# Score products of an attention block that contract 64 and 128 rows, filled up with rows of zero, in place of 16 and 96

## The diff under test

The stacks of keys and values get 128 rows, of which 32 hold zero. The two copies of the first group lie 64 rows apart in place of 32, and each product contracts 64 rows, 48 of which hold zero. Three clears on GpSimd set the rows of zero; the loads of the first group wait for the first of them. The step clear_q, which holds the other two, moves in the list from ahead of load_w_a.1 to behind a_norm.1. No other step moves.

```diff
-load_text.0 load_w_a.0 load_temps.0 load_bias_a load_text.1 clear_q load_w_a.1 load_bias_columns load_raw.0
+load_text.0 load_w_a.0 load_temps.0 load_bias_a load_text.1 load_w_a.1 load_bias_columns load_raw.0
...
+a_norm.1 clear_q w_max.0 turn_x.1>0 take_v.0 first_bias.2>1 high.0 store_kv w_scale.0 w_inverse.0 proj_q.0
...
-        kst = sb("k_stack", [NTERM * DH, 2, QH, TPAD], BF16)
-        vst = sb("v_stack", [NTERM * DH, 2, QH, T], BF16)
+        kst = sb("k_stack", [P, 2, QH, TPAD], BF16)
+        vst = sb("v_stack", [P, 2, QH, T], BF16)
...
-        kst0 = x_home[0:32 + DH, 0:k0_cols].rearrange("p (j t) -> p j t", j=heads[0])
-        vst0 = x_home[0:32 + DH, k0_cols:k0_cols + heads[0] * HALF].rearrange("p (j t) -> p j t", j=heads[0])
+        kst0 = x_home[:, 0:k0_cols].rearrange("p (j t) -> p j t", j=heads[0])
+        vst0 = x_home[:, k0_cols:k0_cols + heads[0] * HALF].rearrange("p (j t) -> p j t", j=heads[0])
...
+            queue.wait_ge(const_set, 5)
             queue.wait_ge(kv0_stored, 16)
...
-                queue.dma_start(stack[32 * f:32 * f + DH, :, 0:s1 - s0],
+                queue.dma_start(stack[64 * f:64 * f + DH, :, 0:s1 - s0],
...
-            pool.memset(kst0[:, :, T:TPAD], 0.0).then_inc(const_set, 1)
+            pool.memset(x_home[:, 0:k0_cols + heads[0] * HALF], 0.0).then_inc(const_set, 1)
...
                 pool.wait_ge(const_set, 8)
+                pool.memset(kst[NTERM * DH:P, :, :, 0:T], 0.0).then_inc(const_set, 1)
+                pool.memset(vst[NTERM * DH:P, :, :, :], 0.0).then_inc(const_set, 1)
+                pool.wait_ge(const_set, 10)
...
-                            weights, columns = kst0[32 * f:32 * f + DH, j, t0:t0 + rows], vst0[32 * f:32 * f + DH, j, 0:s1 - s0]
+                            weights, columns = kst0[64 * f:64 * f + 64, j, t0:t0 + rows], vst0[64 * f:64 * f + 64, j, 0:s1 - s0]
```

More of the change, by code:

```diff
@@ L95 @@
-weigh.2.0.1 w_add.4 exp.52 max.53 weigh.2.0.2 load_v.4 x_abs.0 score.54 exp.53 weigh.2.0.3 max.54 w_take.4
[L96 to L119, removed]
@@ L120 @@
-h_scale.4 final.2 h_inverse.4 store_out.2 h_norm_d.4 h_abs.4 h_add_d.4 h_take_d.4 h_turn.3.0>1 final.1 h_turn.3.1>2
+load_text.0 load_w_a.0 load_temps.0 load_bias_a load_text.1 load_w_a.1 load_bias_columns load_raw.0
+load_w_a.2 load_temps.1 prime_exp a_stats.0 a_mean.0 a_eps.0 a_rstd.0 a_norm.0 first_bias.0>0 turn_x.0>1
+a_stats.1 first_bias.1>2 move_normed.0 a_mean.1 a_eps.1 proj_k.0 a_rstd.1 split_bias proj_v.0 scale_k.0
+a_norm.1 clear_q w_max.0 turn_x.1>0 take_v.0 first_bias.2>1 high.0 store_kv w_scale.0 w_inverse.0 proj_q.0
@@ new lines @@
+move_normed.1 store_bias w_norm_d.0 take_q.0 rest_d.0 w_abs.0 middle.0 w_floor.0 low_d.0 load_k0 load_v0_a
+w_add_d.0 load_bias_rows w_take_d.0 load_text.2 load_temps.2 w_quant_d.0 store_q.0 load_text.3 turn_w.0>0
+store_parts.0 load_tok.0 move_w.0 proj_k.1>1 load_patches a_stats.2 load_tok.1 a_mean.2 load_maps a_eps.2
+proj_v.1>0 scale_k.1 a_rstd.2 a_norm.2 a_stats.3 load_q.0 take_v.1 turn_x.2>1 a_mean.3 proj_q.1>2 load_raw.1
+a_eps.3 move_normed.2 a_rstd.3 high.1 load_raw.2 load_temps.4 a_norm.3 score.0 take_q.1 rest_d.1 score.1
@@ new lines @@
+store_q.1 max.0 middle.1 load_temps.3 score.2 max.1 exp.0 load_raw.3 low.1 proj_k.2>6 max.2 load_feed.0
+exp.1 exp.2 score.3 store_parts.1 scale_k.2 load_raw.5 score.4 max.3 load_feed.1 score.5 load_raw.4 max.4
+exp.3 load_feed.2 turn_x.3>6 max.5 turn_q.0>7 load_feed.3 exp.4 load_feed.4 exp.5 score.6 w_max.1 score.7
+move_normed.3 max.6 move_q.0 score.8 max.7 exp.6 proj_v.2>6 max.8 load_q.1 exp.7 w_scale.1 score.9
+w_inverse.1 exp.8 w_max.2 score.10 w_norm.1 take_v.2 score.11 high.2 invert.0.0 max.9 tok_product>6
@@ new lines @@
+scale_q.0.0 max.10 exp.9 rest_d.2 exp.10 max.11 w_abs.1 load_k.1 w_scale.2 w_inverse.2 middle.2 w_floor.1
+proj_q.2>7 exp.11 add_tokens low.2 a_stats.4 score.12 take_q.2 w_norm.2 a_mean.4 a_eps.4 load_v.1 proj_k.3>6
+max.12 w_max.3 exp.12 a_rstd.4 proj_v.3>7 w_add.1 scale_k.3 w_abs.2 w_scale.3 w_inverse.3 score.13 take_v.3
+w_max.5 store_parts.2 high.3 turn_q.1>6 store_q.2 w_take.1 max.13 proj_q.3>7 w_scale.5 exp.13 w_inverse.5
+w_max.4 move_q.1 w_quant.1 take_q.3 invert.0.1 w_scale.4 store_q.3 w_inverse.4 a_norm.4 rest_d.3 score.14
@@ new lines @@
+score.15 scale_q.0.1 max.14 middle.3 score.16 turn_x.4>6 w_norm.3 max.15 weigh.0.0.0>7 exp.14 load_v.2
+weigh.0.0.1 max.16 exp.15 score.17 low.3 weigh.0.0.2 max.17 exp.16 score.18 max.18 exp.17 score.19
+weigh.0.0.3 max.19 exp.18 store_parts.3 score.20 weigh.0.0.4 load_k.2 max.20 exp.19 score.21 w_floor.2
+exp.20 score.22 max.21 w_add.2 move_normed.4 max.22 score.23 exp.21 weigh.0.1.0>6 max.23 exp.22 load_q.2
+score.24 w_take.2 weigh.0.1.1 max.24 exp.23 score.25 weigh.0.1.2 max.25 exp.24 score.26 w_quant.2 max.26
@@ new lines @@
+exp.25 score.27 weigh.0.1.3 max.27 exp.26 score.28 weigh.0.1.4 invert.1.0 max.28 exp.27 scale_q.1.0 score.29
+w_norm_d.4 exp.28 score.30 max.29 move_sums.0.0 score.31 move_sums.0.1 proj_k.4>7 max.30 store_sums.0 exp.29
+max.31 exp.30 score.32 scale_k.4 proj_v.4>6 max.32 exp.31 exp.32 invert.1.1 score.33 scale_q.1.1 score.34
+max.33 load_attn.0 take_v.4 score.35 high.4 max.34 weigh.1.0.0>6 exp.33 weigh.1.0.1 rest_d.4 weigh.1.0.2
+exp.34 max.35 weigh.1.0.3 middle.4 score.36 exp.35 score.37 low.4 max.36 weigh.1.0.4 w_abs.3 max.37 score.38
@@ new lines @@
+weigh.1.1.0>7 exp.36 residual.0 max.38 store_parts.4 weigh.1.1.1 exp.37 w_floor.3 score.39 c_stats.0
+weigh.1.1.2 w_add.3 exp.38 max.39 score.40 move_sums.1.0 max.40 score.41 exp.39 proj_q.4>6 max.41 load_v.3
+w_take.3 exp.40 c_mean.0 c_eps.0 score.42 exp.41 score.43 max.42 weigh.1.1.3 take_q.4 w_quant.3 w_abs.4
+score.44 max.43 turn_w.1>6 exp.42 max.44 weigh.1.1.4 store_q.4 w_norm_d.5 exp.43 score.45 load_k.3 exp.44
+c_rstd.0 invert.2.0 score.46 max.45 move_w.1 score.47 max.46 exp.45 turn_q.2>6 max.47 exp.46 c_norm.0
@@ new lines @@
+score.48 x_max.0 load_q.4 move_q.2 score.49 max.48 load_q.3 exp.47 scale_q.2.0 turn_w.2>6 load_k.4 max.49
+exp.48 x_scale.0 score.50 x_inverse.0 exp.49 score.51 max.50 x_norm.0 move_w.2 invert.2.1 score.52 max.51
+move_sums.1.1 scale_q.2.1 turn_w.4>6 exp.50 max.52 store_sums.1 weigh.2.0.0>7 exp.51 w_floor.4 score.53
+weigh.2.0.1 w_add.4 exp.52 max.53 weigh.2.0.2 load_v.4 x_abs.0 score.54 exp.53 weigh.2.0.3 max.54 w_take.4
+w_abs.5 weigh.2.0.4 exp.54 score.55 score.56 max.55 move_sums.2.0 score.57 move_w.4 w_quant.4 load_attn.1
@@ new lines @@
+max.56 turn_w.3>7 exp.55 max.57 weigh.2.1.0>6 move_w.3 x_add_d.0 score.58 weigh.2.1.1 exp.56 x_take_d.0
+max.58 weigh.2.1.2 x_quant.0 exp.57 score.59 w_floor.5 x_turn.0>7 exp.58 max.59 score.60 w_add.5 weigh.2.1.3
+move_x.0 max.60 exp.59 score.61 weigh.2.1.4 max.61 exp.60 score.62 w_take.5 turn_q.3>7 exp.61 max.62
+move_sums.2.1 score.63 invert.3.0 score.64 move_q.3 max.63 store_sums.2 turn_w.5>6 exp.62 scale_q.3.0
+turn_q.4>7 max.64 exp.63 residual_d.1 score.65 exp.64 c_stats.1 score.66 c_mean.1 max.65 move_w.5 score.67
@@ new lines @@
+move_q.4 max.66 gate.0.0>6 exp.65 load_attn.2 max.67 exp.66 c_eps.1 w_quant_d.5 score.68 exp.67 score.69
+gate.0.1>7 c_rstd.1 max.68 invert.3.1 c_norm.1 scale_q.3.1 x_max.1 score.70 x_scale.1 silu.0.0 residual.2
+max.69 weigh.3.0.0>6 max.70 weigh.3.0.1 x_inverse.1 c_stats.2 weigh.3.0.2 exp.68 x_norm.1 c_mean.2
+weigh.3.0.3 c_eps.2 exp.69 c_rstd.2 weigh.3.0.4 x_abs.1 c_norm.2 score.71 move_sums.3.0 score.72 x_floor.1
+exp.70 max.71 weigh.3.1.0>6 max.72 weigh.3.1.1 exp.71 weigh.3.1.2 x_add_d.1 exp.72 x_take_d.1 weigh.3.1.3
@@ new lines @@
+invert.4.0 x_max.2 weigh.3.1.4 scale_q.4.0 x_quant.1 x_scale.2 invert.4.1 x_inverse.2 up.0.0>0 x_norm_d.2
+scale_q.4.1 silu.0.1 move_sums.3.1 up.0.1>1 x_abs.2 gated.0.0 store_sums.3 x_floor.2 x_add.2 weigh.4.0.0>0
+gated.0.1 x_turn.1>2 x_take.2 weigh.4.0.1 h_max.0 move_x.1 weigh.4.0.2 x_quant.2 gate.1.0>1 h_scale.0
+h_inverse.0 load_attn.3 h_norm.0 gate.1.1>2 silu.1.0 weigh.4.0.3 h_abs.0 up.1.0>1 silu.1.1 h_add_d.0
+weigh.4.0.4 residual.3 gated.1.0 up.1.1>2 move_sums.4.0 h_take_d.0 store_sums.4 c_stats.3 x_turn.2>0
@@ new lines @@
+h_quant.0 gated.1.1 turn_w.6>1 move_x.2 c_mean.3 c_eps.3 h_max.1 gate.2.0>0 move_w.6 c_rstd.3 h_scale.1
+c_norm.3 gate.2.1>1 x_max.3 silu.2.0 load_attn.4 x_scale.3 x_inverse.3 h_inverse.1 x_norm.3 h_turn.0.1>0
+silu.2.1 h_norm_d.1 h_turn.0.0>2 x_abs.3 turn_w.7>1 move_h.0.1 x_add_d.3 h_abs.1 up.2.1>3 x_take_d.3
+residual.4 move_w.7 move_h.0.0 x_quant_d.3 turn_w.8>0 c_stats.4 x_turn.3>1 c_mean.4 move_w.8 c_eps.4
+up.2.0>2 h_add_d.1 move_x.3 gated.2.1 c_rstd.4 gate.3.0>0 h_take_d.1 c_norm.4 h_quant.1 x_max.4 gate.3.1>1
@@ new lines @@
+silu.3.0 x_scale.4 gated.2.0 x_inverse.4 h_max.2 x_norm.4 up.3.0>0 silu.3.1 h_scale.2 x_abs.4 h_inverse.2
+x_add_d.4 up.3.1>1 x_take_d.4 x_quant_d.4 h_norm_d.2 h_turn.1.0>2 h_turn.1.1>3 h_abs.2 x_turn.4>4 gated.3.1
+down.0>5 move_h.1.0 h_add_d.2 move_h.1.1 move_x.4 h_take_d.2 gated.3.0 h_quant.2 h_max.3 gate.4.0>0
```

(5 more changed lines are left out.)

## The program it belongs to

```python
h = concat([patch_tokens(x), txt], axis=1)                 # (8, 549, 256)
a = layernorm(h)
q, k, v = [(a @ W + b).reshape(b, 16, 16, 549) for ...]
attn = softmax(einsum('bhdt,bhds->bhts', k, v) * temperature)
h = h + einsum('bhdt,bhts->bhds', q, attn).reshape(8, 549, 256)
# feed-forward: inputs and weights quantised to FP4 in blocks of 16
h = h + fp4_linear(silu(fp4_linear(n, w_gate)) * fp4_linear(n, w_up), w_down)   # n = layernorm(h)
```

## Where the time went without the edit

| | |
|---|---|
| median of 2 runs | 174.7 us (174.24 to 175.17) |
| the profiled execution: its time, and span of its slowest core (3) | 176.56 us, 174.8 us |
| spans of the 8 cores | 160.2 to 174.8 us |
| mean granted TensorE clock of core 2, core 3 | 0.915, 0.824 |
| busy on core 3: TensorE, VectorE, ScalarE, GpSimd | 153.0, 121.5, 98.3, 64.0 us |
| granted clock of core 3 in 40 equal slices, in tenths | 9975555555559965999999569957999999999999 |
| granted clock of core 2 in each stretch of 2 us from 32 to 42 us | 0.50 |
| GpSimd on core 3 | nothing from 9.0 to 24.2 us |

### Profiler output for the unedited kernel

One profiled execution on the slowest core, in us unless ns is written; L12 is line 12 of the kernel. 1 busy time (PEld: TensorE's weight loads), 2 busy tenths in 40 slices (PEclk: granted clock), 3 DMA queues, 4 the chain that ended last, 5 costly groups with the idle time before them and its releaser, 6 DMA issues.

```text
span 174.8 us, 2869 instructions; the slowest of 8 cores (160.2 to 174.8 us)
## 1 busy us (share of the span) xinstructions
PE 153.0 (88%) x897; PEld 81.0 (46%) x897; DVE 121.5 (70%) x257; ACT 98.3 (56%) x249; POOL 64.0 (37%) x86
## 2 busy tenths in 40 slices
PE   6855279999999869889997999999999989889793
PEld 6532145646645522234343334445354666546671
DVE  1373633556657995998989639978874999898800
ACT  2224003736663656899999959998753382233310
POOL 6300011200445770741691582823265545131100
PEclk9975555555559965999999569957999999999999
DMA  5822599899403056201145220020011000000001
GB/s 134 178 72 61 87 251 258 209 325 232 90 2 120 0 129 161 61 0 52 28 104 117 67 40 31 16 50 2 0 35 31 8 17 0 0 0 27 30 31 44
DMA packets 15223, 13.54 MB, mean 78 GB/s; under 512 B 3321, under 2 KB 13592, under 8 KB 15209
## 3 DMA queue, kind: packets, MB, share of 16 engines
q1 hardware_dynamic: 14263, 12.48, 28.7%
q10 hardware_dynamic: 946, 0.90, 2.2%
HBM read 9.72 MB, written 3.64 MB: 76 GB/s over the span
## 4 chain that ended last, share of the span: by engine, by line
PE 20%; DVE 15%; ACT 10%; issue 7%; POOL 1%; DVEq 0%; ACTq 0%; POOLq 0%
ACT probs L830 7%; PE ps L1061 5%; PE ps L1088 5%; PE ps L1115 5%; PE ps L1047 3%; DVE neg_max L1212 2%; DVE h_small L1145 2%; DVE temp_home L1255 2%; ACT steps_home L895 1%; DVE scaled_home L1165 1%; DVE scaled_home L428 1%; DVE x_home L1165 1%; POOL scaled_home L428 1%; DVE h_small L1156 1%; DVE x_home L1169 1%
## 5 line engine op out<-in xcount | busy, mean ns | idle before, releaser
L1212 DVE TENSOR_REDUCE neg_max<-ps 128x1 f32<-128x549 f32 x73 | 50.5, 720 | 16.7 <-PE ps L1047 16.6
L830 ACT ACTIVATE probs<-ps,neg_max 128x549 f32<-128x549 f32 x73 | 52.0, 721 | 12.6 <-DVE neg_max L1212 11.2
L1061 PE MATMUL ps<-probs,q_scaled 128*32 128x275 f32 (+5 forms) x340 | 29.2, 428 | 0.0
L1047 PE MATMUL ps<-v_stack,k_stack 96*128 96x275 bf16 (+3 forms) x132 | 24.9, 317 | 2.9 <-ACT probs L830 2.1
L1088 PE MATMUL ps<-w_gate_up_t,x_home 128*128 128x352 f32 (+2 forms) x80 | 26.1, 500 | 0.9 <-issue 0.8
L957 PE MATMUL ps<-kvq_w_home,a_normed_t 128*128 128x256 f32 (+1 forms) x60 | 22.6, 512 | 2.1 <-DMA kvq_w_home<-wkvq_dram 2.1
L1047 PEld LDWEIGHTS ps<-v_stack,k_stack 96*128 96x128 bf16 (+1 forms) x132 | 8.6, 105 | 23.6 <-ACT probs L830 17.5
L1088 PEld LDWEIGHTS ps<-w_gate_up_t,x_home 128*128 128x128 f32 (+2 forms) x80 | 13.1, 186 | 9.6 <-issue 3.7
L680 POOL TENSOR_TENSOR rstd<-var_eps,minus_half 128x1 f32<-128x1 f32 (+3 forms) x10 | 6.7, 666 | 28.2 <-DVE var_eps L1137 28.1
L957 PEld LDWEIGHTS ps<-kvq_w_home,a_normed_t 128*128 128x128 f32 (+1 forms) x60 | 12.2, 228 | 8.2 <-issue 5.2
L830 ACT ACTIVATION_READ_ACCUMULATOR probs<-ps,neg_max 128x1 f32 x73 | 14.9, 204 | 0.0
(11 more groups left out here) (103 smaller groups left out, 206.3 us busy)
## 6 DMA issues: line engine op xcount, KB each, us to landing
split_scratch<-kv_parts SPq DMA_DIRECT2D x4, 384.0 KB, 3.9
w_raw<-w_rows_dram SPq DMA_DIRECT2D x4, 352.0 KB, 7.6
k_stack<-split_scratch SPq DMA_DIRECT2D x18, 68.6 KB, 3.0
v_stack<-split_scratch SPq DMA_DIRECT2D x18, 68.6 KB, 2.8
h_rows<-txt_dram SPq DMA_DIRECT2D x7, 128.0 KB, 4.9
kvq_w_home<-wkvq_dram ACTq DMA_DIRECT2D x3, 256.0 KB, 8.2
tok_w_home<-tok_wt_dram SPq DMA_DIRECT2D x2, 384.0 KB, 6.3
w_raw<-down_rows_dram SPq DMA_DIRECT2D x2, 352.0 KB, 5.8
```

The costliest lines, as they stand in the source:

```text
L830: act.activation(pt[:, g % PROBS, :], unit_scores(g), ACT.Exp, bias=negmax[:, qi % 2, n:n + 1], accum_out=zsum[:, qi % 2, n:n + 1]).then_i ...
L1047: mm = pe.matmul(bank(2 * slot + f, rows, o, o + s1 - s0, base), weights, columns, start=True, stop=True)
L1061: mm = pe.matmul(bank(b, 32, 0, s1 - s0, 32 * e), qs[lo:lo + k, s, c, j, :], pt[lo:lo + k, slot_of(qi, u), s0:s1], start=(c == 0), stop=(c ...
L1212: dve.tensor_reduce(negmax[:, qi % 2, n:n + 1], unit_scores(g), AX_X, ALU.max, negate=True)\
```

## Measured

Faster: a run takes 5.4% less time than it did.

The changed kernel takes 167.82 us (median of 11 runs, 165.32 to 168.31), where the kernel before takes 174.94 us (10 runs, 173.92 to 176.6). By these medians the change gains 7.1 us. The ratio is 0.9462, with a 95% interval of 0.943 to 0.9493, which is 5.4% or 9.4 us of 174.94. Some executions are slow ones, with a lower clock and a longer time on part of the cores: the ratio leaves them out, the medians hold them, and both profiled executions are such. In the profiled execution, which took 168.02 us, the spans of the cores run from 161.1 to 166.2 us; before they ran from 160.2 to 174.8.

The account below looks back on a forecast made before the run. The prediction took TensorE at half its clock to bound the first third of the kernel on the slowest core. Its sum was 174.7 - 9.9 - 3 - 3 + 1 = about 160 us, range 152 to 170 us.

Parts of the forecast that it names:

- 3 us for this: Later clock dips among the 96-row products should shrink, for about 3 us on the slowest core.
- That filled rows lift the clock, zeros or not: First group's score products: activity is measured by filled rows, so 64 rows in place of 16 count as busy enough.
- The strongest way to the other side: Zero rows don't count or 64 are too few; clock stays 0.50: 176 us (within 2%: 0.17; slower: 0.07).
- That the clock would rise when the first products begin: With 64 rows, the clock should rise from 0.50 as the first group's products begin; no size of its own.
- That the extra rows cost TensorE nothing: Score matmuls on x_home, 389 ns at best and 823 ns at worst: extra rows cost no time.
- That the first stage gains 9.9 us: First products from k_stack: core 2, with full clock for part of the stage, at 49.7 us, core 3 at 59.6.
- the cold time of core 2: Core 2 itself was at the low clock for about 10 us in 32 to 42 us, worth perhaps 3 us more.
- That the clears cost at most 1 us: Added clears run on GpSimd, free from 9 to 24 us on core 3, so they cost at most 1 us.

## Review

### Why the time fell, and by less than was forecast

**The main cause.** With score products of 64 rows in the first group of heads, TensorE's clock rises to 2.4 GHz or stays there; with 16 rows it stays at or falls to 1.2 GHz for much of that stage, though the engine is busy without a gap either way. With 16 rows put back alone the kernel took 173.64 us (170.54 to 173.91); the whole change took 166.95 us (165.87 to 168.0) on the same chip, and 167.82 us beside the 174.94 us of the kernel before. With the stacks at 96 rows in both, 16 rows took 177.57 us (174.82 to 179.15) and 64 rows 169.41 us (168.9 to 170.9). The kernel before took 174.6 us beside the kernels with 16 rows and 172.94 us beside those with 64, so 1.7 us of each difference may lie in the time of measuring.

By the first group's stage is meant the time from the first product on x_home to the first on k_stack. It lasts 19.7 to 20.7 us on every core with 64 rows, whichever other part of the change was taken out (five kernels, 40 cores), and 22.8 to 29.7 us with 16 rows (three kernels, 24 cores). The filled-up rows hold only zeros, and they do it all the same. How few rows would do, and whether rows of other values would do more, was not tried. The Trainium skill, "TensorE: Matmul & The Clock Gate", section "Part 1: The HAM clock gate (the "warmup" mystery)", says that a monitor sets the clock by how busy TensorE has been. The trace shows that this is not all: at 16 rows it has 0.50 for stretches in which the engine is 100% busy, and on core 5 of the kernel before a fall from 1.00 to 0.52 between 35 and 45 us without a gap, so the rows that a product contracts matter too, and there the measurement decides.

**The second part.** The last 32 rows of the stacks are worth 2.5 us: 169.41 us with 96 rows, 166.95 us with 128, on one chip, beside each other. Between 90 and 120 us the clock on the slowest core was 0.71 to 0.85 with 96 rows and 0.86 to 1.00 with 128. The forecast had 3 us for this.

**Taken point by point:**

- *That filled rows lift the clock, zeros or not:* right, and shown by the run that put back 16 rows. The strongest way to the other side, that zeros don't count, is refuted by the same run. That the clock would rise when the first products begin was only half of it: on core 5 of the kernel before it was at 1.00 when they began, and what the rows do there is to keep it.
- *That the extra rows cost TensorE nothing:* right. The shortest product took 388 ns with 64 rows and 389 with 16. The forecast took this from the shortest and the longest product of 16 rows, which says nothing of 64; it was an assumption that came true.
- *That the first stage gains 9.9 us, and 3 more for the cold time of core 2:* here the size was wrong; this is the step that failed. The 9.9 us was the distance between two cores of the kernel before at their first product on k_stack, 49.7 and 59.6 us, and all of it was put down to the clock. But core 2 had started its first product at 25.7 us and core 3 at 30.4: 4.7 us of it was an earlier start. For one thing, TensorE on core 3 had waited 2.07 us for a load of the weights (kvq_w_home) ahead of its product at 10.58 us, and core 2 had not. The filled rows don't touch that. Measured over the stage alone, core 2 needed 24.2 us and core 3 29.4, and the shortest stage with 64 rows is 19.7. So the 9.9 us should have been 5.2, and the 3 us for core 2's cold time was too little: from 24.2 to 19.7 it is 4.5. On the slowest core the clock's share was 8.9 us (29.4 to 20.5), not 12.9. With the clock at 1.00 other engines bind too: between 40 and 45 us TensorE, VectorE and ScalarE were busy 5.00, 4.96 and 4.75 us of 5.
- *That nothing is given back later:* this was not considered, and it is a second, smaller reason. Behind the first group TensorE waits 2.33 us for the fifth layer norm on VectorE and twice for ScalarE, and on the slowest core after the change the clock was 0.50 from 60 to 65 us. The slowest core before had such a dip too, 0.76 and then 0.56 between 60 and 70 us. With 128 rows in both, the stack stage (from the first to the last product on k_stack) was 58.3 us in the mean of eight cores behind a first group of 16 rows and 60.8 behind one of 64: 2.5 us of a mean gain of 6.3 us in the first stage (26.3 to 20.0) were returned. Why is open: with 16 rows core 2 had as long a gap (TensorE busy 2.22 us from 55 to 60 us) and its clock stayed at 1.00.
- *That the clears cost at most 1 us:* the reason given, an idle GpSimd, was wrong, and the size cannot be told from chance. GpSimd was indeed idle, but the clears stopped VectorE: a tensor_scalar of 0.41 us took 2.49 us and one of 0.19 us took 2.92. TensorE's wait for the weights that VectorE prepares grew from 5.0 to 5.1 us on the cores without these clears to 5.6 to 9.0 us with them. Most of that was absorbed, because without the clears TensorE next waited for the load of bias_rows (1.3 to 4.4 us before the change), and with them it seldom did. With the clears of the stacks left out, and 96 rows there, the first product started at 30.8 us in the mean of eight cores; with them it started at 29.1 to 31.6 us in five kernels, and at 29.9 us in the kernel before. Longer delays do show: with the stacks cleared by VectorE itself the first product came at 33.7 us. The 2.6 us between the first products of the two slowest cores are therefore not a measure of the clears.

**The sum.** On the slowest core of the profiles: +2.6 us to the first product, -8.9 in the first group's stage, -2.4 in the stack stage, +0.1 in the tail, together -8.6. In the timed runs it was -7.1 us by the medians and -9.4 by the ratio. The forecast's terms were +1, -12.9 and -3, together -14.9. Of the 6.3 us between the two sums 4.0 lie in the first group's stage, 1.6 at the start, 0.6 in the stack stage and 0.1 in the tail. The measured time lies inside the forecast range all the same; the range was wide enough for the term that was too large.

**Where the metric sees it.** Before, the eight cores of one execution spanned 160.2 to 174.8 us; after, 161.1 to 166.2. The fastest core gained nothing, the mean of the eight fell by 3.4 us (166.6 to 163.1), and the slowest fell by 8.6. The change takes away the long stages of 29.4 and 29.5 us that two cores had in that execution, and since the time is that of the slowest core, it sees more of the gain than the mean does.

### What to carry to other kernels

If TensorE is busy without a gap and its granted clock still reads 0.50, look at how many rows its matmuls contract: here rows of zeros cost it no time (388 against 389 ns) and lifted the clock. Don't price such a change by the distance between a fast and a slow core at one point of the program; take the length of the stage on each, and look for the engine that fills it next. A clear on GpSimd isn't free because GpSimd is idle: look at what VectorE runs beside it, and at whether a transfer hides the delay.

### What the runs showed of the hardware that was not expected

- Products of 96 rows, mixed with the products with the queries (128 rows by 32 columns of weights), let the clock dip to 0.71 between 90 and 100 us with TensorE busy 9.90 us of 10; with 128 rows the same stretch had 0.86, also with 9.90 us busy, and the next 20 us had 1.00. Which of the two kinds of product brings the dip was not tried.
- A clear of 32 partitions by 4392 bfloat16 elements took 3.75 to 3.90 us on GpSimd in the changed kernel. On VectorE its row shows 3.72 us, but 4.58 us passed from the start of the first to the start of the second, since the second row has 0.86 us of idle time ahead of it. The Trainium skill, "VectorE: DVE Perf Modes", section "Zero memsets can be issued as uint32 (trn2)", has one cycle per element whatever the type. The 4.58 us for 4392 elements, 1.04 ns each, agree with one cycle at that page's 0.96 GHz; the 3.72 us of the row alone would be 0.85 ns each.
- The record of the granted clock can be missing. On core 0 of the kernel with 16 and 128 rows it reads 1.00 from 30 to 45 us, while the products on x_home have a median of 658 ns, as on core 5, whose record reads 0.50. Durations decide.
